# A new order of jobs and PSUM banks on all five engines of a fused transformer block

**Profile.** One profiled execution on the slowest core, in us unless ns is written; L12 is line 12 of the kernel. 1 busy time (PEld: TensorE's weight loads), 2 busy tenths in 40 slices (PEclk: granted clock), 3 DMA queues, 4 the chain that ended last, 5 costly groups with the idle time before them and its releaser, 6 DMA issues. The chain is left out here.

```text
span 279.4 us, 4965 instructions; the slowest of 8 cores (271.2 to 279.4 us)
## 1 busy us (share of the span) xinstructions
PE 239.7 (86%) x1594; PEld 155.7 (56%) x1594; DVE 196.6 (70%) x589; ACT 159.9 (57%) x322; POOL 135.8 (49%) x193
## 2 busy tenths in 40 slices
...
GB/s 94 211 107 21 0 9 86 137 98 54 132 155 67 72 99 111 103 120 128 134 1 4 2 0 2 0 7 2 1 1 2 0 5 2 1 0 0 2 0 38
DMA packets 6473, 14.04 MB, mean 50 GB/s; under 512 B 1674, under 2 KB 2442, under 8 KB 6442
## 3 DMA queue, kind: packets, MB, share of 16 engines
...
## 5 line engine op out<-in xcount | busy, mean ns | idle before, releaser
L784 ACT ACTIVATE probs<-shared 128x512 f32<-128x512 f32 (+1 forms) x160 | 77.9, 567 | 36.2 <-PE shared L565 26.7
L961 DVE CUSTOM_DVE_ANT_0 shared<-shared,future_strip 128x128 f32<-128x128 f32 (+3 forms) x128 | 61.0, 502 | 5.5 <-PE shared L544 4.9
L544 PE MATMUL shared<-k,q 121*128 121x512 f32 (+2 forms) x192 | 57.5, 396 | 2.1 <-DVE m_parts L989 0.5
L565 PE MATMUL shared<-q,k 123*128 123x256 f32 x320 | 53.4, 302 | 0.9 <-DVE heads L1002 0.3
L1168 POOL TENSOR_SCALAR_AFFINE_SELECT probs<-probs 128x256 f32<-128x256 f32 x64 | 25.7, 424 | 53.7 <-ACT probs L784 53.0
L565 PEld LDWEIGHTS shared<-q,k 123*128 123x128 f32 x320 | 44.0, 194 | 11.7 <-issue 5.5
L964 DVE TENSOR_REDUCE mx<-shared 128x1 f32<-128x512 f32 x64 | 43.9, 686 | 7.6 <-PE shared L544 7.0
L544 PEld LDWEIGHTS shared<-k,q 121*128 121x128 f32 x192 | 32.7, 194 | 20.9 <-DVE mx L961 6.0
L587 PE MATMUL shared<-probs,v_all 128*32 128x256 f32 (+1 forms) x640 | 41.1, 365 | 0.2 <-DVE mx L961 0.2
L1128 POOL TENSOR_TENSOR rstd<-var_eps,half_neg 128x2 f32<-128x2 f32 (+1 forms) x10 | 8.4, 844 | 43.3 <-DVE var_eps L889 43.3
L1140 POOL TENSOR_TENSOR rope_f<-rope_f,table 128x512 f32<-128x512 f32 x14 | 19.6, 1400 | 12.8 <-ACT rope_f L757 12.8
(11 more groups left out here) (136 smaller groups left out, 375.3 us busy)
## 6 DMA issues: line engine op xcount, KB each, us to landing
...
```

What stands on the lines that cost most here:

```text
L544: give(nc.tensor.matmul(ps[:, 0:wide], q_stack[i // HB][0:FLAG_ROW + 1, HG * g + h, i % HB * P:(i % HB + 1) * P], k_stack[kh][0:FLAG_ROW + ...
L565: ins = nc.tensor.matmul(ps[:, hh * Q:(hh + 1) * Q], k_stack[j // HB][0:NROW, h, j % HB * P:(j % HB + 1) * P], q_stack[c * Q // H][0:NROW, ...
L784: freed(nc.scalar.activation(dst, src, ACT.Exp, scale=SCALE), "step", n)
L961: ins = nc.vector.tensor_tensor_reduce(ps, ps, future_strip[:, H - width:H], 1.0, NEVER, ALU.add, ALU.max, accum_out=dst)
```

**Timings so far.**

| what | value |
| --- | --- |
| measured, median of 3 | 279.14 us (278.28 to 281.02) |
| profiled execution | 281.12 us, span of its slowest core (core 3) 279.4 us |
| spans of the eight cores | 271.2 to 279.4 us |
| busy | PE 239.7, DVE 196.6, ACT 159.9, POOL 135.8 us |

**Reference program.**

```python
x = x + attention(layernorm(x))   # x: (4, 1024, 128); 16 heads, causal
x = x + ffn(layernorm(x))         # ternary weights, hidden 512, exact gelu
x = x + rwkv(layernorm(x))        # scan over time
x = x + ffn(layernorm(x))         # the same ffn
...
# attention: latent keys/values of rank 32, latent queries of rank 64
kv_c = rmsnorm(x @ W_kv) * g_kv
q_c = x @ W_q
q = concatenate([q_c @ W_qdec, rope(q_c @ W_qrope)])   # per head 8 + 32
k = concatenate([kv_c @ W_kdec, rope(x @ W_krope)])
attn = softmax(where(causal, q @ k.T / sqrt(40), -inf))
out = (attn @ (kv_c @ W_vdec)) @ W_o
# rwkv: k = exp(min(xm @ Wk.T, 60)), v, r; running sums of k*v and of k
rwkv = sigmoid(r) * (wkv / wk)
```

**Change tried.** All five engines' lists are replaced. The kinds and numbers of jobs stay the same; places in the lists and bank numbers differ. Three lines around them change too: the wait for the constants moves into the first job, and a job kind "filler" is defined that no list holds.

```diff
 PE:
-turn:pro0@0 raw:0@0 qT:0@1 kv:0@2 raw:2@3 raw:7@1 raw:1@0 raw:3@2 content:0:0@4 restack:0:0@5 restack:0:1@0 kvT:0@6 raw:4@7 turn:pro1@0 content:0:1@6
...
-piece:62@3 values:7 piece:63@2 piece:64@5 step:16@0
...
-values:77 values:78 values:79 out:15@5 heads:3@5 project:3@5 turn:ffn2_1@6 hidden:1:2:0@6 hidden:1:2:1@5 hidden:1:2:2@1 hidden:1:2:3@3 turn:ffn1_2@0
-hidden:2:1:0@0 hidden:2:1:1@4 hidden:2:1:2@2 hidden:2:1:3@7 ffn_out:2:1@0 turn:rwkv_2@1 rr:2@1 rk:2@5 rv:2@6 rwkv_out:2@6 ffn_out:1:2@1 turn:ffn2_2@3
+turn:pro0@0 kv:0@0 raw:0@1 qT:0@0 raw:2@2 raw:4@3 raw:1@0 raw:5@1 kvT:0@4 raw:3@5 raw:6@6 restack:0:0@4 restack:0:1@7 restack:0:2@0 content:0:1@2
...
+step:15@7 values:4@2 out:1@6 piece:48@7 piece:49@5 piece:50@3 piece:51@6 maximum:5@4 step:16@0
...
+rwkv_out:1@5 values:78 values:79 out:15@3 heads:3@3 turn:ffn2_1@5 project:3@3 hidden:1:2:0@5 hidden:1:2:1@2 hidden:1:2:2@3 turn:ffn1_2@6
+hidden:2:1:0@6 hidden:2:1:1@7 hidden:2:1:2@4 hidden:2:1:3@1 ffn_out:2:1@6 turn:rwkv_2@3 rr:2@3 rk:2@2 rv:2@5 hidden:1:2:3@5 rwkv_out:2@3 ffn_out:1:2@2
 ACT:
-gelu_table gelu_table:2 turned:pro0 swap:0 qT_copy:0 high:0 swap:1 swap:2 stacked:0:0
+gelu_table:2 gelu_table turned:pro0 swap:0 qT_copy:0 swap:1 high:0 kvT_copy:0 swap:2 stacked:0:0
 DVE:
-ln:pro0 ln_apply:pro0 ln:pro1 rotate:0 kv_mean:0 low:0 rotate:1 kv_scale:0 rotate:2 ln_apply:pro1 low:1
...
-kv_mul:2 scan:2 num:2 divide:2 mix:2 rwkv_add:2 ln:ffn2_2 ln_apply:ffn2_2 ffn_add:1:2 ffn_add:2:2
+ln:pro0 ln_apply:pro0 kv_mean:0 ln:pro1 rotate:0 kv_scale:0 ln_apply:pro1 low:0 rotate:1 rotate:2 low:1
...
+kv_mul:2 scan:2 num:2 divide:2 mix:2 rwkv_add:2 ln:ffn2_2 ffn_add:1:2 ln_apply:ffn2_2 ffn_add:2:2
 POOL:
-flag_rows ln:pro0 rotate:0 ln:pro1 kv_mean:0 rotate:1 rotate:2
+flag_rows ln:pro0 kv_mean:0 rotate:0 ln:pro1 rotate:1 rotate:2
...
+WARM = 12
...
+            def filler(n, *use):
+
+                if n < WARM:
+                    read(pe, *use)
+                pe.wait_ge(pool_set, 1)
+                ps = shared[WHERE[use][0]]
+                square = ones[:].bitcast(BF16)
+                for _ in range(n):
+                    nc.tensor.matmul(ps[:, :], square[:, 0:P], square.unsqueeze(1).broadcast_to([P, 2, 2 * P]), start=True, stop=True)
+
             def turn(name):
                 ps = take("turn", name)
+                if name == "pro0":
+                    pe.wait_ge(const_in, 16)
...
-            pe.wait_ge(const_in, 16)
             for kind, *at in ORDERS["PE"]:
```

More of the change, by code:

```diff
@@ L97 @@
[L97 to L132, removed]
@@ new lines @@
+turn:pro1@7 restack:0:3@0 content:0:0@4 raw:11@7 raw:8@0 restack:1:0@5 restack:1:1@4 kv:1@2 restack:2:0@5 restack:2:1@0 restack:2:2@4 restack:1:2@2
+restack:1:3@5 raw:10@0 restack:3:0@2 restack:3:1@5 restack:2:3@4 piece:0@2 piece:1@3 piece:2@5 kvT:1@4 restack:3:2@2 restack:3:3@1 raw:7@3 raw:9@1
+qT:1@2 piece:3@5 piece:4@4 piece:5@5 piece:6@1 piece:7@4 restack:4:0@5 restack:5:0@1 restack:5:1@4 restack:5:2@2 maximum:0@0 restack:4:1@6
+restack:4:2@5 restack:4:3@1 raw:12@0 piece:8@5 raw:13@6 piece:9@2 piece:10@1 piece:11@3 piece:12@5 piece:13@2 restack:5:3@4 piece:14@1 piece:15@3
@@ new lines @@
+piece:16@5 restack:6:0@4 piece:17@2 piece:18@1 restack:6:1@4 maximum:1@3 restack:6:2@5 restack:6:3@2 v:0@1 content:1:1@4 piece:19@7 piece:20@2
+piece:21@3 restack:7:0@5 restack:7:1@0 restack:7:2@2 restack:7:3@3 piece:22@5 piece:23@4 piece:24@1 raw:14@7 v:1@4 maximum:2@1 piece:25@3 raw:15@5
+step:0@4 step:1@7 step:2@1 piece:26@0 piece:27@2 piece:28@3 piece:29@6 piece:30@0 piece:31@2 piece:32@3 step:3@4 piece:33@6 piece:34@0 piece:35@7
+piece:36@2 piece:37@4 piece:38@1 maximum:3@3 content:1:0@6 values:0@3 step:4@7 values:1 step:5@2 step:6@4 step:7@7 out:0@3 piece:39@6 piece:40@0
@@ new lines @@
+piece:41@1 piece:42@4 piece:43@7 step:8@3 step:9@2 step:10@6 step:11@3 step:12@5 step:13@2 maximum:4@6 step:14@0 values:2@6 values:3 piece:44@1
+piece:45@4 piece:46@3 piece:47@5 step:15@7 values:4@2 out:1@6 piece:48@7 piece:49@5 piece:50@3 piece:51@6 maximum:5@4 step:16@0 step:17@7 step:18@1
+step:19@5 step:20@0 values:5 piece:52@3 piece:53@6 piece:54@4 piece:55@7 piece:56@3 piece:57@1 piece:58@2 out:2@6 values:6@4 step:21@7 values:7
+step:22@6 step:23@5 maximum:6@3 values:8@0 values:9 out:3@4 piece:59@3 piece:60@5 piece:61@2 piece:62@6 step:24@7 step:25@4 step:26@1 step:27@3
@@ new lines @@
+piece:63@7 piece:64@5 piece:65@4 piece:66@2 values:10 piece:67@6 piece:68@1 piece:69@7 values:11 piece:70@3 piece:71@5 values:12@4 out:4@2 values:13
+step:28@1 maximum:7@7 heads:0@6 step:29@3 step:30@0 step:31@5 piece:72@2 project:0@6 piece:73@3 piece:74@7 piece:75@0 piece:76@5 piece:77@2 piece:78@1
+piece:79@3 values:14 values:15 step:32@6 step:33@0 step:34@7 out:5@4 step:35@2 step:36@5 piece:80@1 piece:81@6 values:16@0 piece:82@3 values:17
+piece:83@1 maximum:8@6 piece:84@2 step:37@3 step:38@5 step:39@1 piece:85@7 piece:86@4 piece:87@6 piece:88@3 piece:89@5 piece:90@2 values:18 values:19
@@ new lines @@
+piece:91@4 piece:92@6 step:40@7 step:41@3 step:42@5 step:43@0 step:44@2 step:45@1 step:46@4 step:47@7 piece:93@6 piece:94@3 piece:95@5 piece:96@0
+step:48@6 step:49@2 step:50@3 piece:97@1 piece:98@5 piece:99@4 maximum:9@0 out:6@1 values:20@5 values:21 values:22 piece:100@7 abs_sum@1 values:23
+piece:101@6 piece:102@2 values:24@1 out:7@7 piece:103@6 piece:104@5 piece:105@3 piece:106@2 piece:107@0 piece:108@4 piece:109@6 piece:110@5 step:51@3
+step:52@2 step:53@0 step:54@3 step:55@4 step:56@2 step:57@6 piece:111@0 piece:112@5 piece:113@7 piece:114@3 piece:115@0 piece:116@4 piece:117@2
@@ new lines @@
+values:25 maximum:10@7 values:26 values:27 piece:118@6 piece:119@4 piece:120@0 piece:121@3 piece:122@7 piece:123@2 heads:1@5 piece:124@6 piece:125@4
+project:1@5 piece:126@0 piece:127@3 step:58@7 step:59@5 step:60@2 step:61@7 step:62@5 step:63@6 step:64@4 piece:128@2 piece:129@0 piece:130@7
+maximum:11@3 piece:131@5 piece:132@2 values:28 values:29 values:30@7 step:65@0 step:66@6 step:67@1 step:68@3 step:69@4 out:8@2 step:70@0 step:71@5
+values:31 values:32 values:33 step:72@4 step:73@0 step:74@5 piece:133@2 piece:134@3 values:34 piece:135@0 turn:ffn1_0@4 piece:136@5 piece:137@2
@@ new lines @@
+piece:138@1 piece:139@3 step:75@6 step:76@4 step:77@0 values:35 values:36@5 values:37 step:78@1 out:9@7 step:79@3 step:80@0 step:81@4 step:82@2
+hidden:0:1:0@7 hidden:0:1:1@0 hidden:0:1:2@2 piece:140@4 piece:141@3 piece:142@1 piece:143@6 piece:144@7 values:38 values:39 values:40 piece:145@1
+piece:146@6 piece:147@2 piece:148@3 piece:149@0 step:83@4 hidden:0:1:3@7 piece:150@1 ffn_out:0:1@6 step:84@4 piece:151@1 piece:152@0 step:85@3
+step:86@7 piece:153@6 step:87@4 piece:154@2 piece:155@1 piece:156@3 values:41 values:42@7 values:43 piece:157@5 piece:158@1 step:88@2 piece:159@4
@@ new lines @@
+step:89@3 step:90@6 step:91@5 maximum:12@0 step:92@1 step:93@2 step:94@3 step:95@4 values:44 values:45 maximum:13@1 out:10@2 piece:160@3 piece:161@4
+piece:162@0 step:96@5 piece:163@6 step:97@1 step:98@2 values:46 values:47 values:48@4 step:99@0 out:11@7 step:100@2 step:101@6 step:102@1 piece:164@3
+piece:165@0 piece:166@5 step:103@2 step:104@7 step:105@6 step:106@3 piece:167@1 values:49 values:50 values:51 piece:168@6 step:107@1 step:108@3
+step:109@7 step:110@5 heads:2@2 piece:169@6 piece:170@1 turn:rwkv_0@0 project:2@2 piece:171@7 piece:172@6 piece:173@1 piece:174@0 rv:0@5 piece:175@6
@@ new lines @@
+piece:176@1 piece:177@7 rk:0@0 maximum:14@1 step:111@6 step:112@7 step:113@2 step:114@3 values:52 values:53 values:54 step:115@5 step:116@7 step:117@6
+step:118@2 step:119@0 step:120@3 values:55 values:56@5 values:57 values:58 out:12@1 turn:ffn1_1@2 step:121@4 piece:178@0 piece:179@6 piece:180@1
+piece:181@2 hidden:1:1:0@3 hidden:1:1:1@0 piece:182@7 piece:183@6 values:59 piece:184@1 hidden:1:1:2@2 piece:185@3 piece:186@7 hidden:1:1:3@0
+piece:187@6 ffn_out:1:1@2 piece:188@7 piece:189@6 step:122@3 step:123@0 step:124@2 step:125@4 step:126@1 step:127@7 step:128@3 step:129@6 step:130@0
@@ new lines @@
+values:60 values:61 values:62 step:131@7 step:132@3 step:133@1 step:134@4 step:135@6 step:136@2 step:137@0 values:63 values:64@7 values:65 values:66
+out:13@5 step:138@4 turn:rwkv_1@1 piece:190@6 piece:191@3 step:139@5 step:140@2 step:141@0 step:142@1 rk:1@6 maximum:15@5 step:143@3 rv:1@2 rr:1@6
+values:67 values:68 values:69 step:144@0 step:145@1 step:146@3 step:147@6 step:148@2 step:149@5 step:150@0 values:70 values:71 values:72@3 step:151@1
+step:152@6 step:153@4 values:73 values:74 step:154@0 step:155@1 step:156@7 step:157@5 step:158@6 step:159@2 out:14@4 values:75 values:76 values:77
@@ L137 @@
+rwkv_out:1@5 values:78 values:79 out:15@3 heads:3@3 turn:ffn2_1@5 project:3@3 hidden:1:2:0@5 hidden:1:2:1@2 hidden:1:2:2@3 turn:ffn1_2@6
+hidden:2:1:0@6 hidden:2:1:1@7 hidden:2:1:2@4 hidden:2:1:3@1 ffn_out:2:1@6 turn:rwkv_2@3 rr:2@3 rk:2@2 rv:2@5 hidden:1:2:3@5 rwkv_out:2@3 ffn_out:1:2@2
+turn:ffn2_2@2 hidden:2:2:0@2 hidden:2:2:1@3 hidden:2:2:2@5 hidden:2:2:3@2 ffn_out:2:2@3
 """,
     "ACT": """
```

(61 more changed lines are left out.)

43 lines of the change are left out of this document (15 added, 28 removed).

**Outcome.** Run time went up by 5.2%.

With all five lists replaced the kernel takes 294.42 us (median of 4 runs, 293.71 to 299.76), against 279.87 us for the kernel before (278.28 to 281.02). The ratio is 1.0516, interval 1.0439 to 1.0593. That is 14.6 us more. Some runs, as the one at 299.76 us here and two of the four with idle matmuls further down, are slow ones, which the ratios and their intervals leave out, so kernels are best compared by their ratios.

A forecast was written before the change was run, and what follows sets the result against it. TensorE was taken to hold the middle, so only idle time and low-clock stretches could move. From 279.1 us, 1 (start), 1.5 (attention) and 0 (tail) were taken off, giving 276.6; predicted 276.8 us, range 271.5 to 282.

The forecast's parts named there:

- The middle is held by TensorE: From 100 to 240 us TensorE is busy nearly throughout with the same matmuls, so nothing large can leave there.
- Steps come forward against pieces: Attention, first half: step:16 follows piece:51 instead of piece:64, VectorE's share is spread later; 1.5 us less idle.
- The start saves 1 us: Start: the wait for the first rotation stays, kv_mean:0 moves into idle time ahead of ln:pro1; 1 us saved.
- The low clock ahead of 91 us: From 77 to 91 us, at about half clock: may get shorter, some 3 us more, a chance outside the sum.
- The tail comes out even: Tail: under 0.9 us gained by hidden:1:2:3 leaving the path, about 1 us lost by ffn_add:1:2 ahead of ln_apply:ffn2_2.
- The rival that was named: First units reach stacks later, more TensorE idle before 100 us, some 4 us more low clock: 283 us; slower over 1%: 0.22.

The follow-up runs named there:

- the four with idle matmuls: Changed kernel with idle TensorE matmuls added, 6 ahead of maximum:4 and 11 ahead of step:16, read by nobody: 292.33 us, ratio 1.0315 to the kernel before.

**Why the prediction was wrong.**

It forecast 276.8 us (its sum gives 276.6), a small gain, with a range of 271.5 to 282 us. The kernel takes 294.42 us, against 279.87 us before.

**Main cause.** Ahead of the first transposed score of each attention stage stands a short chain: VectorE joins the row maxima (it takes the larger of two sets of 16 columns), TensorE turns them, VectorE splits them, and a small transfer puts them where the score matmuls read them. In the new order the join of stage 4 stands behind three rotation jobs, and in seven of eight cores the end of that stretch falls on a row of seven causal masks of GpSimd. The join takes 2.72 us there instead of 0.37, or the rotation ahead of it is held up (core 7), and the transfer is issued behind three copies of 256 KB instead of ahead of them. TensorE idles 1.48 us for the join and 2.67 us for the transfer (means), up to 5.19 us in one core, and is at half clock around these waits. That the join's place is the cause is shown by a run: with that one join moved ahead of the three jobs, and nothing else changed, the kernel takes 285.75 us for 294.42. The ratio to the kernel before falls from 1.0516 to 1.0185, 3.3 of the 5.2 per cent (8.7 of the 14.6 us by the medians). The links between, the masks and the large copies, are read from the traces. One core, where the join slipped between masks, shows the same without any change: 277.3 us, with the seven others at 285.2 to 292.0 us.

**The middle is held by TensorE, which is busy for nearly the whole stretch, "so nothing large can leave there".** This was the step that failed: the middle from 100 us on stands in the sum with nothing. It was true of what could leave, but was read as though nothing large could enter. Full occupancy was a property of the old order: stage 4's maxima landed about 4 us before their first step there. The new order left no such slack, and 100 to 140 us lost its full clock. The kernel with the new order only from 83 to 143 us took 294.73 us, as much as the whole change, though without the late join: it lost by more time at half clock (46.2 us in all for 35.6) and by waits at its own seams. So an order in the middle can cost some 5 per cent in more than one way.

**Steps come forward against pieces, VectorE's share is spread later, and 1.5 us of idle time go.** The sign was wrong. Idle time of TensorE from 60 us to the first transposed score of stage 8 rose from 4.6 to 10.2 us (means). Steps, the transposed scores, need the maxima, and bringing them forward shortened the time for join, turn, split and transfer. But putting the steps back by a few jobs, alone, gave 298.91 us: TensorE then waits for VectorE instead. And with these steps at their new place but the join at its old one (new order from 97 to 130 us only, 288.58 us), TensorE didn't wait for the maxima ahead of stage 4. What was missing was the forward place of the join, not the late place of the steps. VectorE had no slack later either: before the change it was busy 36.5 and 38.0 of 40 us from 100 to 180 us, more than the 35.2 from 60 to 100. Its idle time between 30 us and the start of stage 8 did rise, from 10.0 to 20.3 us, but it is still 18.8 us with the join moved, so it tells little of the cost.

**The start saves 1 us.** Up to 30 us the idle time does fall, from 16.0 to 15.1 us. The reason given holds for nothing of it: the mean wait for the first rotation is 5.42 us for 5.46. From 30 to 60 us, which the sum left out, 2.0 us come back: piece:0, the first score for the row maxima, now waits 2.09 us (mean) for the transfer of its content (L557 at 48.31 us in core 3), where it had no such wait before. Up to 60 us that is about 1 us more idle and 1.7 us more at half clock, so the start costs 1 to 2 us.

**The low clock ahead of 91 us may get shorter, 3 us as a chance.** It did: 0.76 and 1.00 in core 3's two stretches for 0.54 and 0.50. But by then less work lay there, and the half clock came back behind the new waits; in sum busy time at half clock rose from 27.7 to 35.6 us. The Trainium skill, page "TensorE: Matmul & The Clock Gate", section "HAM oscillation — how this bites in real kernels", describes waits between groups of matmuls that put the clock down again and again; the trace agrees: in core 3 the clock is 0.83 from 98 to 101 us, behind a wait of 2.43 us, 0.99 from 101 to 106 us, and 0.50 from 106 to 109 us, around the end of the 5.19 us of idle time.

**The tail comes out even.** It costs a little: idle time behind the last step is 15.6 for 14.7 us, and 12.0 for 9.3 us at half clock, so about 0.9 + 2.7 / 2 = 2.3 us. The wait ahead of rwkv_out did shrink, from 5.0 to 3.8 us in core 3, and a new one of 0.93 us stands ahead of the last transposes, as forecast.

**The rival that was named** (first units later, more idle time before 100 us, 4 us more low clock, 283 us) went the right way. It had idle time before 100 us, but not its place nor its cause, and reached 35 per cent of the way, (283 - 276.8) to (294.4 - 276.8) being 6.2 to 17.6.

With the join moved about 5 us over the kernel before are left (ratio 1.0185). They are read from the traces of the two kernels, not shown one by one: 1.2 us more idle and 3.2 us more at half clock up to 60 us, 1.7 us more idle from there to the first transposed score of stage 4, 1.4 us more up to that of stage 12, and 0.6 us more idle and 0.8 us more at half clock in the tail.
